# Layer 2's rows kept by a transfer in place of ScalarE's copy, and the logarithm placed ahead of the last factors in front of the loop

## The edit

The copy of x3 is taken out of ScalarE's list and made a transfer in SyncE's queue, at the head of each round, with the same two waits; the semaphore x3_ready goes up by 16 for it. In front of the loop, ScalarE's first logarithm of the adjacency is placed before the factors of layer 2 in place of after the keys.

```diff
--- before.py
+++ after.py
@@ -531,6 +531,12 @@
                     for n, part in enumerate((k_hi, k_lo, k_hi)):
                         move(k_raw, n, part, g)
 
+            def keep_x3(b):
+
+                sp.wait_ge(out_ready, b.count(IT // 2))
+                sp.wait_ge(rows2_emptied, b.count(IT, IT))
+                sp.dma_start(x3_kept[:], x3[:]).then_inc(x3_ready, 16)
+
             def store(b, n):
                 sp.wait_ge(out_ready, b.count(IT // 2, IT // 2))
                 sp.dma_start(out_tiles[n], out_rows).then_inc(stored, 16)
@@ -550,6 +556,7 @@
 
             def round_of(ring, n, a, b, into, following, source):
 
+                keep_x3(b)
                 if n is not None:
                     sp.wait_ge(exp_adj_ready, a.count(IT, IT))
                     load_adj(source)
@@ -571,6 +578,7 @@
             with sp.Fori(0, B - 2) as i:
                 round_of(Bb, Batch(i, 2), Batch(i, 1), Batch(i), i, i + 1, i + 2)
             round_of(BF, None, Batch(B - 1), Batch(B - 2), B - 2, B - 1, None)
+            keep_x3(Batch(B - 1))
             store(Batch(B - 1), B - 1)
             sp.wait_ge(stored, 16 * B + START)
 
@@ -628,7 +636,7 @@
 
             def attention_residual(ring, b):
 
-                pool.wait_ge(x3_ready, b.count(1, 1))
+                pool.wait_ge(x3_ready, b.count(16, 16))
                 for n in range(2):
                     ring.wait_emptied(pool, b, ("back", n))
                     rows = slice(2 * n, 2 * n + 2)
@@ -730,12 +738,6 @@
 
                 act.wait_ge(probs_a_used, b.count(A_GROUPS, (p + 1) * IT))
                 nc.scalar.activation(heads_1[:, p, :], heads_a[:], ACT.Copy).then_inc(heads_a_emptied, 1)
-
-            def keep_x3(b):
-
-                act.wait_ge(out_ready, b.count(IT // 2))
-                act.wait_ge(rows2_emptied, b.count(IT, IT))
-                nc.scalar.activation(x3_kept[:], x3[:], ACT.Copy).then_inc(x3_ready, 1)
 
             def adjacency_logarithm(b, s):
 
@@ -827,6 +829,7 @@
                 act.wait_ge(weights_loaded[1], 16 * N_WEIGHT_LOADS)
                 exp_adjacency_turned(A1, a, n, False)
                 a_features(A0, a, 1)
+                adjacency_logarithm(a, 0)
                 factor_rows(A0, a, a, 1, fc_rows_0, g_hl_0)
                 factor_columns(A0, a, 1)
                 values_2(A0, a, (0,))
@@ -837,7 +840,6 @@
                 q_or_k(B0, a, a, None, "q")
                 gate_rows(B0, a, a)
                 q_or_k(B0, a, a, None, "k")
-                adjacency_logarithm(a, 0)
                 a_heads(n, 2)
                 a_heads(n, 3)
 
@@ -848,7 +850,6 @@
                 def keep(u):
                     keep_turned(Bb, b, u)
 
-                keep_x3(b)
                 exp(0)
                 exp(1)
                 exp(2)
@@ -1258,7 +1257,7 @@
             def second_layer_rows(b, it, heads=heads_a):
                 dve.wait_ge(rows2_filled, b.count(IT, it + 1))
                 if it == 0:
-                    dve.wait_ge(x3_ready, b.count(1))
+                    dve.wait_ge(x3_ready, b.count(16))
                 nc.vector.reciprocal(recip_2[:, it:it + 1], heads[:, D:D + 1]).then_inc(recip_2_ready, 1)
                 dve.wait_ge(recip_2_ready, b.count(IT, it + 1))
                 nc.vector.scalar_tensor_tensor(x3[:, it, :], heads[:, 0:D], recip_2[:, it:it + 1],
```

## What the kernel has to compute

```python
# layer 1 (8 heads) and layer 2 (1 head)
h = layer_norm(x) @ W                       # (512, 256)
e = leaky_relu(s[:, :, :, None] + t[:, :, None, :], 0.2) + adj[:, None]
x = softmax(e) @ h + x
# layer 3: x is now the kernel's x3
scores = Q @ K^T / sqrt(32) + a[:, :, None] + c[:, None, :] + log(adj + 1e-9)
out = softmax(scores) @ V + x               # this residual is read from x3_kept
```

## Where the time went without the edit

| | before |
|---|---|
| time, median of 3 (lowest to highest) | 1665.41 us (1662.03 to 1665.67) |
| profiled execution: its time, its span | 1665.8 us, 1664.0 us |
| TensorE (PE) busy | 1463.3 us, 88% |
| ScalarE (ACT) busy | 1185.0 us, 71% |
| VectorE (DVE) busy | 1063.2 us, 64% |
| GpSimd (POOL) busy | 217.9 us, 13% |
| mean granted TensorE clock | 0.958 |
| ScalarE idle before the last factors in front of the loop (88.42 us) | 3.94 us |
| median time of a 512 KB store of the output until it landed | 3.5 us |

### One profiled run, no edit

How to read it: one execution, slowest core, us unless ns; L and a number is a source line. 1 busy time by engine, 2 the same in 40 slices (tenths; PEclk the granted TensorE clock), 3 DMA queues, 4 the chain that set the end, 5 groups by cost and what they waited for, 6 DMA issues and landing times.

```text
span 1664.0 us, 32748 instructions
## 1 busy us (share of the span) xinstructions
PE 1463.3 (88%) x9680; PEld 922.6 (55%) x9680; DVE 1063.2 (64%) x3190; ACT 1185.0 (71%) x2367; POOL 217.9 (13%) x192
## 2 busy tenths in 40 slices
PE   4787988989898997989989798998989989798977
PEld 2334646466464655656466464745657465565644
DVE  5855566766666686576676656676676667656434
ACT  2327677776776877677786767777687687867777
POOL 1002020111101011110111102011110101111100
PEclk8899999999999999999999999999999999999989
DMA  5004040221403123040322304022140312303030
GB/s 150 13 1 116 21 134 0 71 82 39 114 14 101 38 51 102 20 133 0 88 64 51 102 20 131 2 70 82 28 125 11 92 50 51 102 20 96 21 97 13
DMA packets 62163, 104.67 MB, mean 63 GB/s; under 512 B 14614, under 2 KB 32918, under 8 KB 62134
## 3 DMA queue, kind: packets, MB, share of 16 engines
q1 hardware_dynamic: 61030, 103.78, 23.7%
q10 hardware_dynamic: 1104, 0.53, 0.1%
HBM read 44.44 MB, written 8.39 MB: 32 GB/s over the span
## 4 chain that ended last, share of the span: by engine, by line
issue 71%; PE 11%; POOL 9%; ACT 5%; DVE 3%; POOLq 0%; DMA 0%; SPq 0%; ACTq 0%; DVEq 0%
POOL q_lo L604 2%; POOL x L626 2%; POOL rstd L597 2%; ACT logits L785 1%; DVE probs_a L1215 1%; PE ring_b L1737 1%; PE heads_a L1653 1%; PE ring_a L1609 1%; POOL k_lo L604 1%; ACT turned L798 1%; PE heads_b L1755 1%; POOL ac_parts L612 1%; PE ring_b L1707 1%; POOL qk_f L635 1%; PE heads_a L1686 1%
## 5 line engine op out<-in xcount | busy, mean ns | idle before, releaser
L785 ACT ACTIVATE logits<-logits,row_max 128x512 f32<-128x512 f32 x512 | 367.4, 721 | 78.3 <-DVE row_max L1284 77.0
L1284 DVE CUSTOM_DVE_ANT_0 logits<-ring_b,log_adj 128x512 f32<-128x512 f32 x512 | 341.7, 686 | 103.1 <-issue 50.1
L1737 PE MATMUL ring_b<-ident,logits 128*128 128x128 f32 x2048 | 308.3, 284 | 85.2 <-ACT logits L785 76.4
L798 ACT ACTIVATE turned<-ring_b 128x512 f32<-128x512 f32 x512 | 289.5, 593 | 94.7 <-PE ring_b L1737 93.9
L1737 PEld LDWEIGHTS ring_b<-ident,logits 128*128 128x128 f32 x2048 | 248.2, 145 | 163.8 <-issue 57.7
L1215 DVE SCALAR_TENSOR_TENSOR probs_a<-ring_a,fc_cols,exp_adj_t 128x512 f32<-128x512 f32 x480 | 327.8, 743 | 12.1 <-PE ring_a L1629 12.1
L1653 PE MATMUL heads_a<-probs_a,v 128*32 128x512 f32 x1024 | 257.3, 623 | 13.8 <-ACT heads L732 6.8
L1729 PE MATMUL ring_b<-k_stack,q_stack 100*128 100x512 f32 x512 | 231.4, 489 | 31.3 <-DVE v L1270 29.2
L1653 PE MATMUL heads_a<-probs_a,fc_cols 128*32 128x512 f32 x1024 | 257.2, 623 | 0.0
L1729 PEld LDWEIGHTS ring_b<-k_stack,q_stack 100*128 100x128 f32 x512 | 96.4, 196 | 86.7 <-DVE v L1270 42.0
L1653 PEld LDWEIGHTS heads_a<-probs_a,v 128*32 128x32 f32 x1024 | 54.1, 112 | 134.1 <-issue 85.2
(11 more groups left out here) (130 smaller groups left out, 2176.0 us busy)
## 6 DMA issues: line engine op xcount, KB each, us to landing
adj_rows<-in_adj_dram SPq DMA_DIRECT2D x16, 1024.0 KB, 6.3
log_adj<-in_adj_dram SPq DMA_DIRECT2D x32, 512.0 KB, 3.5
q_stack<-q_hi SPq DMA_DIRECT2D x128, 128.0 KB, 2.3
k_stack<-k_hi SPq DMA_DIRECT2D x128, 128.0 KB, 2.4
x_rows<-in_x_dram SPq DMA_DIRECT2D x16, 512.0 KB, 6.0
q_stack<-q_lo SPq DMA_DIRECT2D x64, 128.0 KB, 2.4
k_stack<-k_lo SPq DMA_DIRECT2D x64, 128.0 KB, 2.4
out_dram<-qk_f SPq DMA_DIRECT2D x16, 512.0 KB, 3.5
```

Source lines behind the costliest of these rows:

```text
L785: nc.scalar.activation(tile, tile, ACT.Exp, bias=row_max[:, it, h:h + 1], scale=-1.0, accum_out=row_sum[:, it, h:h + 1]).then_inc(probs_b_ ...
L798: nc.scalar.activation(turned[:, n % TURNED, :, t * P:(t + 1) * P], bank_b(ring, ("turned", u)).rearrange("p (j i) -> p j i", i=P), ACT.Co ...
L1284: nc.vector.tensor_tensor_reduce(logits[:, u % LOG_BUFS, :], bank_b(ring, ("score", u)), log_adj[:, it, :], -1.0, FAR, ALU.add, ALU.min, r ...
L1737: mm = nc.tensor.transpose(bank_b(ring, ("turned", u))[:, jt * P:(jt + 1) * P], logits[:, u % LOG_BUFS, jt * P:(jt + 1) * P], ident[:])
```

## Forecast, written ahead of the run

TensorE is busy 88% of the span, so its stops at round heads count. 13 rounds at 1.7 us make 22, last rounds at most 1 each, about 1.3 lost ahead: 22 us less, 1643 us, between 1629 and 1656.

## Measured

New time over old: 0.9892, so faster.

| | before | changed |
|---|---|---|
| median (lowest to highest) | 1664.94 us (1662.03 to 1665.67) | 1646.37 us (1645.99 to 1646.92) |
| ratio | | 0.9892, 95% interval 0.988 to 0.9905 |
| span of the profiled execution | 1664.0 us | 1644.2 us |
| TensorE busy | 1463.3 us | 1463.2 us |
| ScalarE busy | 1185.0 us | 1157.0 us |

What follows compares the result with a forecast made beforehand.

Steps and rivals of the forecast that it cites:

- The chain at the head: Head of every round: removing wait and copy, with the table load expected to go, brings ScalarE's logarithm about 1.7 us earlier.
- were the load to stay, 1.4 us: Round head: if the table load remained, ScalarE would reach its logarithm 1.4 us earlier instead of about 1.7.
- In front of the loop: Ahead of the loop: one more table load, about 1.3 us, lands behind a wait for the target's maximum.
- The loop: Over 13 rounds, 1.7 us saved at each head make 22 us.
- a higher clock behind a shorter stop: Behind each head: a shorter TensorE stop may keep the granted clock higher, worth some us.
- The last two rounds: In the last two rounds the removed copies return at most 1 us each.
- The queue: The 512 KB transfer delays adjacency rows: half a us lost 13 times gives 1672 us; expected to take back a few us.

## Review

### Why the prediction was right, and where its terms were off

**The main cause.** A time of 1643 us was predicted and 1646.37 measured. ScalarE's copy at the head of each round had two waits, first that for GpSimd. A load of its function table sat behind this wait and ahead of the copy, so 1.28 us of load followed a wait of 3.34 us, and TensorE stood 3.44 us for the first exponential behind them. Taking the load out of this place is enough for most or all of the gain: with only the two waits swapped, so that the load runs during the wait for GpSimd and load and copy are still in every round, the kernel took 1650.82 us against 1664.34, 13.5 us of the 18.6; with only the logarithm moved, so that there is no load at the head, 1646.28; with only the transfer in place of the copy, 1645.42; with both, 1645.23 and 1646.37 in two measurements. The two parts of the change are not added up: each alone brings the whole.

**The chain at the head: right.** The prediction took the wait, the load and the copy as one chain ahead of the first exponential, with about 1.7 us of it to gain because the third exponential hangs on VectorE. Counted from the mark, GpSimd's first addition of the output at the end of the round before, ScalarE's second logarithm came 1.9 us earlier (its load at 244.02 in place of 246.07, with the mark itself 0.2 earlier), and VectorE's read of the adjacency rows 2.0 us earlier.

**The step that failed: "were the load to stay, 1.4 us".** The prediction let the load run behind the wait for the maximum wherever it stood at the head, and so gave the moved logarithm a share of its own. With the transfer alone and the logarithm where it was, the load ran at 237.11, right behind the work before it, and the exponential's single wait followed with 1.62 us still to go. In these kernels the load stands ahead of the last wait of its instruction and behind the other: with the copy's two waits swapped it ran at 238.45, and 1.98 us of the wait for GpSimd were still to go behind it. So keeping the load would have cost the changed kernel nothing, in place of 0.3 us a round, and moving the logarithm had no share of its own beside the transfer. The Trainium skill ("ScalarE: Activation LUTs", Step-by-step: what each stage is for) says that the compiler places the load right before the ACTIVATE that needs it; these traces agree, and show that of two waits one then comes before the load. The same page of the Trainium skill (What ACT_TABLE_LOAD costs) gives 1283 ns for the load, which is the trace's number, and adds about 1380 ns of drain for a switch. In this kernel no such time is seen: the copy of the kernel before started at 242.88, 1.29 us after its load began.

**In front of the loop: mis-sized.** The prediction gave 1.3 us to one more load behind the wait for the target's maximum. The timeline of the changed kernel there:

```profile
86.81 1.28 ACT L710 ACT_TABLE_LOAD   x1
...
87.61 0.14 DVE L1181 TENSOR_SCALAR t_max<-t_max 1x1 f32<-1x1 f32 x1
...
88.11 0.68 ACT L710 ACTIVATE logits<-ring_a,t_max 1x512 f32<-1x512 f32 x1
```

The load ran before the maximum was there and held the factors, which have this one wait, 0.36 us behind it (87.75 to 88.11). Even so they started earlier than before (88.42), as the maximum itself came 0.64 us earlier.

**The loop: 17.0 us in place of 22.** The gain at the head was as large as said, but of some 1.9 us a round 1.31 reached the end. The rest fits what the granted clock did. The windows of TensorE's first 30 us of the second round, before (stretch, length, busy, granted clock, DMA share, GB/s):

```profile
238.98:242.98 4.00, 2.35 (x17) 1.00 0.30 112
242.98:250.98 8.00, 6.21 (x27) 0.79 0.77 248
250.98:254.98 4.00, 3.14 (x23) 1.00 0.00 0
254.98:268.98 14.00, 10.55 (x54) 1.00 0.00 0
```

and changed:

```profile
238.78:242.78 4.00, 3.16 (x22) 1.00 0.23 85
242.78:250.78 8.00, 6.70 (x35) 1.00 0.94 315
250.78:254.78 4.00, 3.01 (x15) 1.00 0.00 0
254.78:268.78 14.00, 11.36 (x51) 0.76 0.00 0
```

The stretch of 4 to 12 us behind the mark had 0.79 in all 13 rounds before and 1.00 in all 13 after; here the prediction's guess, a higher clock behind a shorter stop, was right. But from 16 to 30 us the clock was 0.88 or 1.00 before, and is 0.76 or 0.88 after, in every round: TensorE falls from 2.4 to 1.2 GHz there (0.50 in the window from 258.78 to 262.78 us, after 1.52 us of work in the 4 us ahead of it), behind a pause that both kernels have (1.9 us for VectorE's value rows). Summed over windows that cover the first 97 us of each of the 13 rounds, as length times (1 - clock), the low clock comes to 3.3 us a round before and 2.8 in the changed kernel. But before, 1.7 of it lay in the first 12 us, and in the changed kernel all of it lies behind them, 1.2 us a round more than before. In the changed kernel the five rounds with 1.7 us of it took 97.0 us on average and the eight with 3.4 us took 97.9, in both of its traces; that is 0.55 us a round over all 13, about what is missing of the 1.9.

With only the logarithm moved the low clock comes to 2.2 us a round, 6.9 us less than in the changed kernel over 13 rounds, and they take 1265.4 us against 1268.7, although the first exponential starts 3.60 us behind the mark in place of 2.19. The traffic that the transfer adds is not the reason: with a quarter of it the time was 1645.68 against 1645.23 us. That the clock is the reason is read from traces and not shown by a run. The sum is a rough measure too, as in the kernel before rounds with 1.7 and with 3.4 us of it both took 98.28 us. Why the clock falls in one stretch and not the other stays open.

**The last two rounds: right for one of them.** At most 1 us each was said; 1.1 and 1.5 came. In the second trace of the changed kernel it was 1.1 and 0.2, so only the final round's gain stands. Here the copy was off ScalarE with no load involved, and the moved logarithm alone brings almost nothing (80.3 and 58.9 us against 80.3 and 59.0).

**The queue: right that it costs little.** The prediction feared that the adjacency rows, behind 512 KB more in the queue, would land at 252.5 us, 0.5 us too late. VectorE read them at 249.86, after 0.33 us of waiting; all such waits of the trace are 6.0 us in 11 places, most of it one wait ahead of the loop that the kernel before also had (3.4 us).

Together: the terms as forecast are 22 for the loop, 2 for the last rounds, less 1.3 in front of the loop. The loop's was 5.0 us too large, and the other two were 2.1 us too low (2.6 in place of 2, and 0.2 gained in place of 1.3 lost), which leaves the 19.8 us between the two spans. That the total came so near is in part luck: the two small terms erred against the large one.

### What to carry to other kernels

Look where a table load stands between the waits of its instruction: in the kernel before, putting the long wait last gained 13.5 us of 1664 with no work removed. When two parts of a change shorten the same chain, run each alone, as both may be worth the whole. Where TensorE pauses several times in a round, a gain at one pause is only safe after the granted clock behind the next ones has been looked at.

### What the runs showed of the hardware

A round whose first exponential starts sooner is not always a faster round. Over 13 rounds with the same 7867 instructions TensorE was busy 1166.2 us in the changed kernel and 1153.2 us with only the logarithm moved, though its idle time was 102.6 us in the former and 112.2 in the latter. By the trace the same matmuls thus took 13 us more, which outweighed the 9.6 us less of idle time. The low clock, 6.9 us more over these rounds, covers about half of the 13; the rest was not taken apart.

The mean granted clock alone says little about the time: two executions of the kernel before on one chip had 0.946 and 0.956 and took 1663.4 and 1664.3 us.

Where an instruction had two waits, its table load ran between them: behind a 3.34 us wait for GpSimd when that wait came first, and during it when it came last.

The 512 KB transfer from one on-chip buffer to another landed in 3.5 us (128 KB in 2.2 us), and at the same time the 1 MB of adjacency rows behind it took 6.2 us, where they took 6.3 without it; the 512 KB of x's rows behind both took 6.9 us in place of 6.0. The core's traffic in the 8 us behind the head rose from 248 to 315 GB/s.
